# ScalarE's function tables named by the program: logarithm with exponential, sigmoid with tanh, gelu at the router's end

**Trace summary.** How to read it: one execution, slowest core, us unless ns; L and a number is a source line. 1 busy time by engine, 2 the same in 40 slices (tenths; PEclk the granted TensorE clock), 3 DMA queues, 4 the chain that set the end, 5 groups by cost and what they waited for, 6 DMA issues and landing times. The chain is left out here.

```text
span 579.5 us, 19205 instructions
## 1 busy us (share of the span) xinstructions
PE 492.2 (85%) x8506; PEld 381.0 (66%) x8506; DVE 282.6 (49%) x612; ACT 309.4 (53%) x535; POOL 187.5 (32%) x163
## 2 busy tenths in 40 slices
PE   0466999999899899899899999898787549999992
PEld 0335787687587678678678778687575427676761
DVE  2538566576376467476455555431302703334331
ACT  2497564865963963974874495330614523333330
POOL 3406326246046043234323323310010034444431
PEclk9978899999799699899877989755755679999997
DMA  7170000001001000100100000049101132333310
GB/s 238 44 283 20 2 3 21 2 3 40 19 5 40 20 2 5 39 2 4 38 2 2 22 20 3 4 155 382 49 1 36 1 91 68 98 96 97 99 58 27
DMA packets 14771, 31.04 MB, mean 54 GB/s; under 512 B 4009, under 2 KB 9003, under 8 KB 14434
## 3 DMA queue, kind: packets, MB, share of 16 engines
q1 hardware_dynamic: 10946, 18.65, 9.2%
q0 software_dynamic: 3744, 11.17, 6.5%
HBM read 22.54 MB, written 7.26 MB: 51 GB/s over the span
## 5 line engine op out<-in xcount | busy, mean ns | idle before, releaser
L558 DVE SCALAR_TENSOR_TENSOR arena<-arena 128x256 f32<-128x256 f32 x96 | 50.2, 571 | 4.3 <-PE ps L907 3.9
L1257 PE MATMUL ps<-arena 128*128 x92 | 44.8, 609 | 0.3 <-issue 0.3
L850 PE MATMUL ps<-arena 128*128 128x256 f32 x128 | 44.5, 507 | 0.2 <-DVE arena L677 0.2
L1274 PE MATMUL ps<-arena 128*128 x184 | 43.8, 380 | 0.8 <-ACT arena L508 0.8
L271 POOL TENSOR_TENSOR arena<-arena 128x512 f32<-128x512 f32 x8 | 8.4, 1052 | 100.9 <-ACT arena L366 100.9
L317 POOL DMA_INDIRECT out<-arena x23 | 22.7, 989 | 55.3 <-DVE arena L812 55.3
L310 POOL DMA_INDIRECT arena<-rows_of,arena x23 | 22.3, 969 | 48.6 <-DVE arena L795 41.9
L843 PE MATMUL ps<-arena 128*128 128x256 f32 x128 | 35.8, 428 | 2.5 <-DVE arena L558 2.5
L1274 PEld LDWEIGHTS ps<-arena 128*128 128x128 f32 x184 | 33.2, 190 | 5.3 <-issue 1.5
L850 PEld LDWEIGHTS ps<-arena 128*128 128x128 f32 x128 | 31.2, 255 | 8.0 <-issue 1.3
L802 DVE TENSOR_TENSOR arena<-ps,arena 128x512 f32<-128x512 f32 x23 | 15.9, 692 | 38.6 <-PE ps L1257 38.6
(11 more groups left out here) (286 smaller groups left out, 1272.0 us busy)
## 6 DMA issues: line engine op xcount, KB each, us to landing
arena<-W SPq DMA_DIRECT2D x16, 512.0 KB, 7.3
rows_of<-arena SPq DMA_DIRECT2D x16, 256.0 KB, 2.8
arena<-b SPq DMA_DIRECT2D x1, 2048.0 KB, 16.0
arena<-W SPq DMA_DIRECT2D x4, 256.0 KB
arena<-b SPq DMA_DIRECT2D x1, 1024.0 KB, 18.5
arena<-consts SPq DMA_DIRECT2D x1, 986.5 KB, 6.6
arena<-rows_of,arena POOLq DMA_INDIRECT x23
out<-arena POOLq DMA_INDIRECT x23
```

Source lines behind the costliest of these rows:

```text
L558: last = V.scalar_tensor_tensor(out=mix[j % 3][:, p, :], in0=xx[:, p].rearrange("p b t -> p (b t)"), scalar=mixed_by[MIXES[j]][:, p:p + 1] ...
L850: last = mul(ps[:, bank, c * C:(c + 1) * C], src[:, kt, c * 128:(c + 1) * 128], w[:, kt, :], start=kt == 0, stop=kt == 1)
L1257: last = mul(ps[:, 2 + q % 2, :], x_sT[q % 2][:, p, :], W1_sb[:, bass.ds(e * (2 * HID) + p * HID, HID)], start=p == 0, stop=p == 1)
L1274: last = mul(ps[:, 6 + q % 2, 0:C], hT[q % 2][:, m, :], W2_sb[:, bass.ds(e * (HC * C) + m * C, C)], start=m == 0, stop=m == HC - 1)
```

**Starting point.**

| what | value |
|---|---|
| median of 3 runs | 588.88 us (584.87 to 594.46) |
| profiled execution: time, span | 581.34 us, 579.5 us |
| TensorE, ScalarE, VectorE, GpSimd busy | 492.2, 309.4, 282.6, 187.5 us |
| table loads on ScalarE: 10 lines with 8 each, 3 lines with 1 | 83 of 1283 ns |
| the recurrence's copies L427 start at | 96.36, 138.79, 184.77, 231.24, 276.58, 326.25, ..., 407.91 us |
| TensorE idle at L994 until ScalarE's L430 ended | 11.5 us, 6 times, longest 2.4 |
| mean granted TensorE clock, 192 to 196, 196 to 200, 200 to 204 us | 0.67, 0.50, 0.55 of full speed |
| 86 to 98, 98 to 110, 110 to 122, 122 to 132 us | 1.00 in each |

**Computes.**

```python
h = take(weight.T, x) + bias
# attention, on layernorm(h); xr, xw, xk, xv, xa, xg are mixes of a token with the one before it
w = -softplus(-(w0 + tanh(xw @ w1) @ w2)) - 0.5
k, v, r = xk @ Wk, xv @ Wv, xr @ Wr
v = v + (v_first - v) * sigmoid(v0 + xv @ v1 @ v2)
a = sigmoid(a0 + xa @ a1 @ a2)
g = sigmoid(xg @ g1) @ g2
kkh = k * k_k;  kkh = kkh / maximum(norm(kkh, per head), 1e-12)
S = S * exp(-exp(w)) + (S @ -kk) (kk * a)^T + v k^T;  y = S @ r      # token after token
y = (y - mean) / sqrt(var + eps) * ln_w + ln_b + rt
h = h + (y * g) @ Wo
# feed-forward, on layernorm(h)
gates = softmax((x @ w_red) @ normalised(wg).T);  e = argmax(gates)
h = h + (gelu(x @ W1[e] + b1[e]) @ W2[e] + b2[e]) * max(gates)
```

**Change tried.** Which table is loaded, and where.

Through a turn's order the loads left are one ahead of tanh (P.lwa) and one ahead of the decay's exponential (P.decay). At the start there is one of set 6, and after the router's last exponential one of set 10.

```diff
+SIGMOIDS, LOGS_AND_EXPS, GELUS = 2, 6, 10
...
+            loaded = []
+
+            def table_of(functions):
+                if not loaded or loaded[-1] != functions:
+                    A.add_instruction(mybir.InstLoadActFuncSet(name=nc.get_next_instruction_name(), act_func_set_id=functions))
+                    loaded.append(functions)
+
+            table_of(LOGS_AND_EXPS)
             act.wait_ge(s["zeroed"], 2)
...
                 if step == "F.rstd":
+                    table_of(LOGS_AND_EXPS)
                     act.wait_ge(s["mom1_ok"], n)
                     A.activation(stdev[:, 0:CH], moments[:, 0:CH, 1], ACT.Ln, bias=eps_ln).then_inc(s["sd1_ok"], 1)
+                    table_of(LOGS_AND_EXPS)
                     act.wait_ge(s["sd1_ok"], n)
                     A.activation(rstd[:, 0:CH], stdev[:, 0:CH], ACT.Exp, scale=-0.5).then_inc(s["rstd1_ok"], 1)
...
                 elif step == "P.lwa":
+                    table_of(SIGMOIDS)
                     act.wait_ge(s["lwa_ps"], n)
                     A.activation(low_w[0:64, :], ps[0:64, 1, 0:NT], ACT.Tanh)
...
                 elif step == "P.decay":
+                    table_of(LOGS_AND_EXPS)
                     act.wait_ge(s["cum_ps"], n)
...
             A.activation(exps, ex, ACT.Exp).then_inc(s["exp_ok"], 1)
+            table_of(GELUS)
```

**Effect.** New time over old: 0.9226, so faster.

The kernel takes 541.87 us (median of 10 runs, 536.80 to 547.44) where the kernel before took 586.19 in runs beside it (583.75 to 594.46): ratio 0.9226, 95% interval 0.9187 to 0.9266, 44.3 us less. The profiled executions are 542.04 us after and 581.34 before, 39.3 us apart; their spans are 540.1 and 579.5 us.

What follows compares the result with a forecast made beforehand. TensorE, busy almost without a break from 40 to 408 us, was taken as the bound; ScalarE counts where TensorE waits or its clock then falls. Savings of 17.7, 1, 7, 5 and 3 sum to 34 us: 555 us, range 542 to 568.

Steps and rivals of the forecast that it cites:

- the fall of the clock comes from TensorE's wait: Full turns: four loads ahead of L430 make TensorE wait 2.40 us, then the clock falls to 0.50; both should go.
- its strongest doubt: Clock falls unrelated to that wait, VectorE's chain holds turns at 46 us: 592 us; no chance of its own given.
- the quiet turn: The turn from 96.36 us, without R's two loads: no such wait, clock 1.00, 42.4 us; the four following were measured against it.
- a little shorter: Turns becoming a little shorter than 42.4 us: 3 us.
- The 17.7 us: Four turns of 46.0, 46.5, 45.3 and 49.7 us, together 17.7 us more than the turn of 42.4.
- a later wait: The later, smaller wait of 0.9 us in a turn: adds 1 us.
- The start: TensorE's waits for L344 and L369, 6.5 and 3.7 us, shrink by about 5 us.
- The last slab: Load pairs of R and O on the chain, at waits of 2.34 and 3.34 us, and the last R's: about 7.

**Why the time fell by more than predicted.**

**The cause.** 83.4 us of table loads left ScalarE, and 44.3 us of that came off the kernel: the part that stood where another engine waited. Most of it is four loads, 5.1 us, in each full turn of the pipeline, ahead of the copy that TensorE's next product waits for. TensorE stood idle there for 2.40 us, and its clock then fell from 2.4 to 1.2 GHz (granted clock 0.50) for some 7 to 10 us. The four full turns gave 23.2 of the 39.4 us by which the span shrank. With these 16 loads alone put back the kernel took 568.37 us in place of 541.87, that is 26.5 of the 44.3 us; the two were not timed side by side, which leaves some 4 us of doubt.

**The place, not the number.** Sixteen loads each time: ahead of the copy 568.37 us, behind it 551.37, at the two ends 553.14. Eight loads where ScalarE waits anyway left the four full turns at 163.25 us, the same as without them (163.39 in the second profile of the kernel after). In the four turns, with one profile of each kernel, the parts add up: loads ahead of the copy 183.30 us, 19.9 more than without; loads behind it 167.78, 4.4 more; together 24.3, and the kernel before needed 24.1 more (187.46).

**The clock, right and tested.** The prediction said that the fall of the clock comes from TensorE's wait and would go with it; its strongest doubt was that the clock falls on its own. With the loads back and the idle time filled with repeated matmuls, the kernel took 550.45 us in place of 568.37, though nothing that the wait was for came sooner. The kernel after took 539.49 us beside it, 11.0 less. In the profiled executions the four turns fell from 183.30 to 173.32 us. So of the 19.9 us that these loads cost there, 10.0 were the clock and about 9.6 (4 x 2.4) the wait itself. The Trainium skill, "TensorE: Matmul & The Clock Gate", section "HAM oscillation — how this bites in real kernels", describes this for longer waits, on transfers: the gate throttles in a wait between bursts of matmuls, and the next burst starts at the lower clock. The traces show it for shorter ones: behind each wait of 2.40 us the granted clock fell to about 0.50.

**The step that failed: the quiet turn as a floor.** The prediction took the one turn without a wait for the copy, 42.4 us, for what a full turn would become, and allowed 3 us over all turns for "a little shorter". Three of the four full turns came out at 39.9 us, so these four gave 23.2 us and not 17.7. The quiet turn was no floor, for two reasons. It still held four loads behind the copy, and two lines of the trace before show a wait there and TensorE busy for 40.36 of 42.40 us (stretches view: TensorE's busy time comes first):

```profile
113.67 0.40 PE L916 MATMUL ps<-arena 128*64 128x256 f32 x1 [0.74 <-ACT arena L418]
96.40:138.80 42.40, 40.36 (x1004) 32.01 (x994) 27.23 (x56) 28.06 (x49) 17.89 (x15) 1.00 0.04 9
```

Four loads behind the copy put back alone made turns of 41.4 us out of 39.9: 1.5 us a turn that the prediction didn't count. And the quiet turn is by itself longer than a full one: in the kernel after, without these loads, it still took 41.3 us, with TensorE busy for 40.36 of them where a full turn has 39.7. Why it is longer wasn't tried.

The 17.7 us also held something that didn't go. The longest of the four turns before, 49.7 us, had a second fall of the clock, to 0.61 from 312 to 316 us and 0.54 from 316 to 320, with TensorE busy and no wait just ahead of it. Such a fall stands in the kernel after too: its one turn of 44.5 us, 4.6 more than its neighbours. So the four turns gained some 4 x 2.5 us over the sum and lost 4.6 of them again.

**The other terms.** Over all turns the sum had 21.7 us (17.7, 1 for a later wait, and the 3), and the profiles show 26.6. The start was to give 5 us and gave 5.6. The last slab was to give 7, and the stretch behind the last copy became 7.2 shorter, but that agreement is luck: two of the waits there shrank, from 2.34 us to nothing and from 3.34 to 0.61, which is 5.1 us, and in a second profile of the kernel after, in which the second wait was as short, the whole stretch was only 0.2 us shorter than before, at a lower clock. That profile has 7.5 us less at the start and 31.4 less in the turns, so only the four full turns (23.2 and 24.1 us less) come out alike in both. With the loads of both ends put back alone the kernel took 553.14 us, 11.3 more than without, and the waits of 2.34 and 3.34 us were back. In all the sum was 33.7 us against 39.4 and 39.1 in the spans.

**The base.** The larger part of the miss of 13.1 us is arithmetic. The prediction took a sum read from an execution of 581.34 us away from a median of 588.88 (three runs). The ten runs of before have their median at 586.19, and the profiled execution is shorter than all of them. The after side's profiled execution lies at its median (542.04 and 541.87). So 588.88 less 541.87 is 47.0 us, of which the spans show 39.4 and the choice of the base makes 7.5. The measured 541.87 lies 0.13 us under the range, which began at 542.

**Gelu's load** moved to the router's end and cost nothing either way: TensorE's first wait for gelu is 1.6 us in both traces.

**What stays open.** How much the loads behind the copy cost: 1.5 us a turn where the clock stayed at 1.00, 4.4 us over the four turns of the shortest run (the kernel after, with which it is compared, lost some 3 us to a fall of the clock in one of its turns), 9.5 us by the medians of runs from 541.59 to 568.17 us. And what makes the clock fall while TensorE is busy.

**What to carry to other kernels.**

Take a load of a function table, or any removable work, by its place: ask at each occurrence who waits behind it, since here eight of them cost the turns nothing, and four in a turn cost 5.0 us, twice the wait of 2.40 us that the trace shows. When a wait of TensorE goes, count the slow matmuls behind it too. Before a turn that looks undisturbed is taken for the floor, check whether it is free of what you remove and whether it does the same as the others. And take a saving away from the time of the execution in which it was read. ScalarE's functions are cheap to group: the Trainium skill, "ScalarE: Activation LUTs", section "Table sets: the hidden batching unit", advises to group calls by set and names one set with both logarithm and exponential; here that took the loads from 83 to 18.

**What the runs showed of the hardware.**

A load took 1283 ns wherever it stood, and just as long when the set it loads was the one already in place (the 16 of an experiment: 20.5 us). The Trainium skill, "ScalarE: Activation LUTs", section "What ACT_TABLE_LOAD costs", gives the same 1283 ns, and about 1380 ns more for a drain. No row here shows the second. ScalarE's timeline in the kernel after, at a switch from set 2 (sigmoid and tanh) to set 6 (logarithm and exponential):

```profile
116.58 0.59 ACT L464 COPY arena<-ps 128x512 f32<-128x512 f32 x1 [1.26 <-PE ps L1202]
117.19 1.28 ACT L333 ACT_TABLE_LOAD   x1
118.48 0.66 ACT L415 ACTIVATE arena<-ps 128x256 f32<-128x256 f32 x2
```

The copy ended at 117.17 us and the exponential began at 118.48, so the switch cost 1.31 us.

The granted clock also fell while TensorE was busy by the profile without a break. The stretches view of the kernel after shows it (stretch in us, length, busy us of TensorE, its weight loads, VectorE, ScalarE, GpSimd; granted clock, DMA share, GB/s):

```profile
156.00:160.00 4.00, 4.00 (x68) 3.69 (x64) 1.43 (x4) 2.85 (x5) 2.64 (x2) 1.00 0.02 4
160.00:164.00 4.00, 4.00 (x81) 2.87 (x85) 3.93 (x11) 1.29 (x4) 0.86 (x1) 0.70 0.00 0
164.00:168.00 4.00, 4.00 (x68) 3.23 (x61) 0.74 (x3) 0.00 (x0) 3.44 (x4) 0.50 0.24 67
168.00:172.00 4.00, 4.00 (x102) 3.08 (x104) 0.88 (x3) 1.93 (x4) 0.00 (x0) 0.52 0.01 5
172.00:176.00 4.00, 4.00 (x147) 3.32 (x140) 3.23 (x6) 0.02 (x1) 1.33 (x1) 1.00 0.02 4
```

That turn took 44.5 us where its neighbours took 39.9. In the second profile of the same kernel another turn had such a fall, and took 43.0. In both, and in the fall of this kind in the kernel before, it set in at the same product of the turn, the one that makes the gate: it took 1.88, 2.01 and 1.93 us where it takes 1.13 in turns without a fall. Which work brings it on wasn't tried.
